# One input load moved from ScalarE's queue to SyncE's, and eight more idle matmuls at the start

### Which function is being tuned?

```python
xn = layernorm(x)                       # x: 4 x 1024 x 128, float32
# a complex decaying scan along the sequence, one decay and angle for each of 128 channels
y = (conv(xn, init * phazor**t) + last_conv * phazor**(t + 1)).real * gate
# a gated FFN, every operand rounded to FP4 in blocks of 16 with a scale
xq = fp4(xn)
h = silu(xq @ fp4(w_gate).T) * (xq @ fp4(w_up).T)      # 352 wide
out = x + y + fp4(h) @ fp4(w_down).T
```

### What does the change do?

The load of group 1 of x leaves ScalarE's program and stands in SyncE's, third, ahead of the three weight loads. `keep_warm` at the start runs 27 matmuls in place of 19. What is computed is the same.

```diff
@@ block.sync
             sp.dma_start(x_all[:, 0:2, :], x_tiles[0][:, 0:2, :]).then_inc(s_x[0], 16)
             sp.dma_start(x_all[:, 2:TG, :], x_tiles[0][:, 2:TG, :]).then_inc(s_x0b, 16)
+            sp.dma_start(x_all[:, TG:2 * TG, :], x_tiles[1]).then_inc(s_x[1], 16)
             for n in range(3):
                 sp.dma_start(w_raw[:, W_COLS[n]], w_in[:, W_COLS[n]]).then_inc(s_w[n], 16)
@@ block.scalar
             act.dma_start(par[:, :], params_in[:, :]).then_inc(s_par, 16)
-            act.dma_start(x_all[:, TG:2 * TG, :], x_tiles[1]).then_inc(s_x[1], 16)
             unit_matrix(0)
             decay_rate()
@@ block.tensor
             open_banks()
-            keep_warm(19, 0)
+            keep_warm(27, 0)
             round_first(0)
             round_weight(0)
```

### Where does the old version spend its time?

How to read it: one execution, slowest core, us unless ns; L and a number is a source line. 1 busy time by engine, 2 the same in 40 slices (tenths; PEclk the granted TensorE clock), 3 DMA queues, 4 the chain that set the end, 5 groups by cost and what they waited for, 6 DMA issues and landing times.

```text
span 117.9 us, 2343 instructions
## 1 busy us (share of the span) xinstructions
PE 108.4 (92%) x655; PEld 83.2 (71%) x655; DVE 103.9 (88%) x221; ACT 102.1 (87%) x226; POOL 101.0 (86%) x121
## 2 busy tenths in 40 slices
PE   0897779989989999999999999999999999999992
PEld 0896446646358577877685886787888787979791
DVE  0799999999999999999999999998999899999500
ACT  4499978989999999999999789989988699579860
POOL 4679999895899999999999999999899999999000
DMA  3992000000000000020002000200020001020212
GB/s 95 342 375 97 3 0 0 3 0 8 0 0 0 0 0 6 0 89 0 0 0 97 0 3 0 81 8 0 6 89 0 0 30 59 6 83 6 78 36 67
DMA packets 3467, 4.90 MB, mean 42 GB/s; under 512 B 512, under 2 KB 1664, under 8 KB 3456
## 3 DMA queue, kind: packets, MB, share of 16 engines
q1 hardware_dynamic: 3168, 4.51, 10.8%
q10 hardware_dynamic: 288, 0.27, 0.8%
HBM read 2.67 MB, written 2.10 MB: 40 GB/s over the span
## 4 chain that ended last, share of the span: by engine, by line
PE 73%; ACT 9%; DVE 9%; issue 3%; DMA 3%; ACTq 0%; DVEq 0%
PE ps_o L1313 17%; PE ps_g L1245 15%; PE ps_u L1264 14%; PE ps_h L1283 9%; PE ps_u L1271 7%; DMA x_all<-x_in 3%; PE ps_o L1302 3%; ACT xn L811 3%; PE ps_x L1216 3%; PE ps_x L1230 2%; DVE bn L1532 1%; DVE ps_u L1696 1%; DVE ps_u L1605 1%; ACT silu L855 1%; ACT xbig L832 1%
## 5 line engine op out<-in xcount | busy, mean ns | idle before, releaser
L1245 PE MATMUL ps_g<-wg_T,xq_T 128*128 128x352 f32 x64 | 25.0, 472 | 1.8 <-ACT silu L855 1.2
L1313 PE MATMUL ps_o<-wd_T,hq_T 128*128 128x128 f32 x174 | 23.1, 276 | 0.0
L1313 PEld LDWEIGHTS ps_o<-wd_T,hq_T 128*128 128x128 f32 x174 | 21.6, 192 | 1.9 <-issue 0.4
L1264 PE MATMUL ps_u<-wu_T,xq_T 128*128 128x352 f32 x64 | 22.5, 464 | 0.0
L861 ACT COPY hq_T<-ps_h 128x384 f32<-128x384 f32 x32 | 15.4, 481 | 3.4 <-PE ps_h L1283 3.4
L1283 PE MATMUL ps_h<-ident,hq 128*128 128x128 f32 x96 | 15.9, 275 | 0.3 <-ACT hq_T L861 0.2
L855 ACT ACTIVATE silu<-ps_g 128x352 f32<-128x352 f32 x32 | 15.0, 468 | 1.1 <-PE ps_g L1245 0.7
L1696 DVE TENSOR_TENSOR ps_u<-silu,ps_u 128x704 f32<-128x704 f32 (+1 forms) x17 | 14.3, 842 | 1.4 <-PE ps_u L1264 1.3
L1264 PEld LDWEIGHTS ps_u<-wu_T,xq_T 128*128 128x128 f32 x64 | 11.3, 190 | 5.3 <-DVE hq L1743 1.0
L1735 DVE TENSOR_TENSOR ps_u<-ps_u,inv 128x704 f32<-128x704 f32 (+1 forms) x17 | 14.5, 852 | 0.4
L1743 DVE TENSOR_TENSOR hq<-ps_u,den 128x704 f32<-128x704 f32 (+1 forms) x16 | 13.4, 840 | 1.6 <-PE ps_u L1271 1.4
(11 more groups left out here) (168 smaller groups left out, 245.1 us busy)
## 6 DMA issues: line engine op xcount, KB each, us to landing
out<-x_all SPq DMA_DIRECT2D x7, 256.0 KB, 2.0
x_all<-x_in SPq DMA_DIRECT2D x6, 256.0 KB, 4.7
w_raw<-w_in SPq DMA_DIRECT2D x2, 192.0 KB, 3.7
x_all<-x_in SPq DMA_DIRECT2D x2, 128.0 KB, 2.5
x_all<-x_in ACTq DMA_DIRECT2D x1, 256.0 KB, 3.4
out<-x_all SPq DMA_DIRECT2D x4, 64.0 KB, 1.5
w_raw<-w_in SPq DMA_DIRECT2D x1, 176.0 KB, 4.1
par<-params_in ACTq DMA_DIRECT2D x1, 3.5 KB, 2.4
```

The lines of the kernel that those rows point to most:

```text
L1245: pe.matmul(ps_g[:, 0:I], x_cols(t), wg_T[:, :], start=True, stop=True).then_inc(s_gate, 1)
L1264: pe.matmul(slot(q)[:, j, 0:I], x_cols(t), wu_T[:, :], start=True, stop=True).then_inc(s_up, 1)
L1313: m = pe.matmul(out_cols(t), hq_T[t % NHT][:, c * P:(c + 1) * P], wd_T[:, c, :], start=False, stop=(c == NCH - 1), skip_group_check=True)
```

### How long did it take before?

| | before |
|---|---|
| median of the timed runs | 120.22 us |
| time of the profiled execution | 120.49 us |
| its span, first to last instruction | 117.9 us |
| PE busy | 108.4 us (92%) |
| DVE busy | 103.9 us (88%) |
| ACT busy | 102.1 us (87%) |
| POOL busy | 101.0 us (86%) |
| HBM traffic | 2.67 MB read, 2.10 MB written |
| chain that ended last | PE 73%, ACT 9%, DVE 9%, issue 3%, DMA 3% |

### Did it help?

The edit cost 0.62% of the run time.

The changed kernel takes 120.81 us (median of 13 runs, 120.04 to 121.63), the kernel before 119.85 us (13 runs, 119.62 to 120.49). The ratio is 1.0062, with a 95% interval of 1.0042 to 1.0083: slower by 0.62%, or 0.74 us (0.0062 x 119.85). The two medians stand 0.96 us apart, the two means 0.77 us. The changed kernel also scatters more, over 1.59 us for 0.87.

A forecast was written before the change was run, and what follows sets the result against it. The prediction took the opening's chain of dependent steps (group 1's load, VectorE, TensorE's roundings) as the bound, with the added matmuls the larger term: 120.2 + 0.45 = 120.6 us, range 119.6 to 121.4.

The forecast's parts named there:

- VectorE's scale_weight(0) waiting for TensorE: At the opening, VectorE's scale_weight(0) starts at 12.2 to 12.3 us instead of 11.78, after TensorE's longer batch: 0.45 us lost.
- the added matmuls end near 11.7 us: TensorE's warming batch at the start: 16 more records cost about 1.8 us, the batch starting about 0.4 us earlier.
- scale_weight(0) starts 0.5 to 0.6 us after round_first: In the opening, round_weight(0) follows round_first and is done some 0.5 us later; VectorE's scale_weight(0) then starts at 12.2 to 12.3.
- ScalarE without the load starts TensorE about 0.4 us earlier: At the start, ScalarE no longer issues a 0.45 us load before its table load and unit matrix, which TensorE's first matmul awaited.
- group 1 lands within 0.3 us of before: Moved load of x: starts 0.4 us later but no longer shares the engines with the weights, so lands within 0.3 us.
- the added matmuls buy no speed: TensorE after the first batch: short float32 records already run at their fast pace with 19 matmuls, so no gain.
- a loss at the start is seldom won back: Whole kernel: TensorE is busy nearly all of the time later, so what the opening loses is seldom regained.
- The other side, 119.5 us by an earlier start of two engines: Opening: ScalarE and TensorE start 0.4 us earlier, bringing group 1 and the opening's tail forward; chance of faster by over 0.5% 0.17.

### Why was the prediction right, and where steps of it were wrong?

The forecast was 120.6 us, slower by 0.45 us, with the cost laid on the eight matmuls; measured were 120.81 us and a slowdown of 0.62%, 0.74 us. The side was right, and the matmuls are one of two causes. The other, the later load, was put at nothing, and the loss was sized too small. Its place, VectorE's scale_weight(0) waiting for TensorE, was right in the traces where the matmuls set the time, three of five.

**The main cause.** The change lets two things arrive late at the same point, and each execution pays for the later one. One is the operand that TensorE rounds, behind the late load of group 1; the other is the end of the warming batch. Five traces of the changed kernel, in us (the fifth tile is VectorE's first work on group 1; the operand, which TensorE's round_first rounds, is ready where ScalarE's xbig ends; scale_weight(0) needs what TensorE rounds next; it and the first product of the FFN are VectorE's, by their starts; the last column is the start of the last piece of the chain that ended last). The execution traced before counts 120.49 us, but its span, 117.9 us, is like those of the runs of 119.7 to 119.9 us, so the traces are compared by moments inside the span:

| profiled time | fifth tile starts | operand ready | batch ends | scale_weight(0) | first product | last piece |
|---|---|---|---|---|---|---|
| before, 120.49 | 4.58 | 10.86 | 10.37 | 11.78 | 17.88 | 115.68 |
| 120.19 | 5.09 | 11.26 | 11.37 | 12.18 | 18.28 | 116.02 |
| 120.33 | 5.26 | 11.43 | 11.24 | 12.35 | 18.45 | 116.26 |
| 120.64 | 5.10 | 11.27 | 12.03 | 12.62 | 18.73 | 116.50 |
| 120.99 | 4.67 | 10.83 | 12.17 | 12.75 | 18.86 | 116.64 |
| 120.94 | 5.28 | 11.45 | 11.94 | 12.52 | 18.63 | 116.40 |

In the first two the load sets the time: the chain that ended last begins with it, before and in the first of them:

```profile
1.16 3.39 DMA x_all<-x_in
...
17.88 0.90 DVE ps_u L1696
```

```profile
1.64 3.43 DMA x_all<-x_in
...
18.28 0.90 DVE ps_u L1696
```

In the last three the chain runs through the batch. The first product starts 0.40, 0.57, 0.85, 0.98 and 0.75 us later than before, 0.71 us on average, and the last piece of the chain 0.68 us later on average, close to the measured 0.74 us. Five traces are few for so close a match.

How much is owed to each depends on which is taken first. Where the load sets the time, the first product starts 7.02 us after the operand is ready (before, and in the first two traces); so the late operand by itself would cost 0.40, 0.57, 0.41, -0.03 and 0.59 us, 0.39 us on average, and the batch adds 0.32 us on top. Where the batch sets it, the product starts 6.69 to 6.70 us after the batch's end. By that the batch by itself would cost an estimated 0.18, 0.05, 0.85, 0.98 and 0.75 us, 0.56 us on average, and the load adds 0.15 us.

Each part alone agrees. With only the load moved, the one traced run at full clock had scale_weight(0) 0.54 us late and took 120.43 us. With only the matmuls added, the operand was not late and TensorE started 0.49 us later than in the changed kernel; the kernel took 121.18 us against 119.78. One test did not bear it out: the changed kernel with 23 matmuls in place of 27 took 120.76 to 120.92 us in its three runs at full clock, no less. In the one that was traced a weight load also came late, and the operand was ready after the batch's end.

**That the added matmuls end near 11.7 us: right on average, and too simple.** The batch was priced at one fixed length. It ended at 11.24 to 12.17 us, 11.75 on average. The 54 records took 7.53 to 8.46 us; the kernel before had 6.17 us for its 38, and with only the load moved the same 38 took 6.66. That the average fits the price, taken from a single trace and a later batch, is partly luck. The windows show where the lengths differ: in each trace the batch begins at 6 to 9 records a microsecond and goes on at 11 or 12, and what moves is when the pace changes. In the first trace of the changed kernel it had changed at 7 us, in the 120.99 us one at about 8 (columns: window, PE busy and records, granted clock, DMA share, GB/s):

```profile
6.00:7.00 1.00, 1.00 (x8) 1.00 0.73 170
7.00:8.00 1.00, 1.00 (x12) 1.00 0.96 367
```

```profile
6.00:7.00 1.00, 1.00 (x6) 1.00 0.90 307
7.00:8.00 1.00, 1.00 (x7) 1.00 1.01 354
8.00:9.00 1.00, 1.00 (x10) 1.00 0.97 367
9.00:10.00 1.00, 1.00 (x12) 1.00 1.01 387
```

The granted clock in these rows is 1.00 (2.4 GHz) throughout, so the change of pace is seen in the records alone, and no row here shows its cause. The Trainium skill ("TensorE: Matmul & The Clock Gate", Part 1, "What's actually happening") says that TensorE starts at the slower clock and that how many matmuls run slow differs between runs of one kernel. The traces agree with the second half, in that the same 54 records took 7.53 to 8.46 us; the first half no row here shows, as the granted clock reads 1.00 from the start.

**That scale_weight(0) starts 0.5 to 0.6 us after round_first: too short.** The sum let round_first start near 11.7 us and scale_weight(0) at 12.2 to 12.3. But the trace before already had 0.79 us between the two starts (10.99 and 11.78), and the five traces have 0.74 to 0.78. Round_first started at 11.40 to 12.01 us, 11.72 on average, as forecast, and scale_weight(0) 0.70 us later than before on average. That is most of the gap between the forecast 0.45 us and the measured 0.74.

**That ScalarE without the load starts TensorE about 0.4 us earlier: right.** TensorE's first matmul moved from 3.39 to 2.90 us.

**That group 1 lands within 0.3 us of before: wrong; this is the step whose mechanism failed.** It was issued 0.48 us later, and the hope was that less competition would win that back. The fifth tile started 0.09, 0.51, 0.52, 0.68 and 0.70 us later than before. In the first trace the load took 3.43 us from the start of its issue, for 3.39 before: nothing was won back. Nor does the traffic show a gain: between 3 and 4 us the kernel before moved data at 346 GB/s, the changed one in its first trace at 139 (same columns as above, before and then after):

```profile
3.00:4.00 1.00, 0.61 (x7) 1.00 1.00 346
```

```profile
3.00:4.00 1.00, 1.00 (x9) 1.00 0.77 139
```

In the trace where group 1 was only 0.09 us late the same window showed 300 GB/s. When the two half loads of group 0 were made one, so that group 1 was issued at 1.16 us again, VectorE no longer waited for it. The Trainium skill ("DMA: Bandwidth & Descriptors", "Issuing engines are not separate DMA queues") says that issuing from several engines saves only the issue time on the sequencer, usually small beside the transfer itself. The traces agree, with 0.42 to 0.45 us an issue beside 3.4 us for the load, but here that time stood at the head of the kernel's chain, on both engines.

**That the added matmuls buy no speed: right beside the load in its old place, doubtful beside the moved one.** In the kernel before, with 19 matmuls, the 24 timed runs with a listed clock had a mean granted clock of 0.999 or more, and the slowest of all 37 took 120.49 us. With only the load moved, three of four runs fell to 0.86 to 0.986 and took up to 131.34 us; with one load for group 0 and 19 matmuls it was three of ten. TensorE there ends its batch earlier and idles 1.15 to 1.16 us ahead of round_first, where it idled 0.63 us before. In the 41 runs of the changed kernel with a listed clock, with 27 matmuls, the mean was never under 0.999. So beside the moved load the extra matmuls go with a clock that holds. It is not shown in which stretch the clock falls, since no run with a fallen clock was traced, nor is the gap shown to be its cause: the one-load kernel with 27 matmuls had one run of five at 0.953, and 23 matmuls one of four at 0.986.

**That a loss at the start is seldom won back: right.** Of 0.40, 0.57, 0.85, 0.98 and 0.75 us at the first product, 0.34, 0.58, 0.82, 0.96 and 0.72 us were still there at the last piece of the chain. The spans are 0.5 to 1.3 us longer than before; the rest of that lies behind the last piece, in two traces above all (2.56 and 2.80 us of tail for 2.22), and was not followed up.

**The other side, 119.5 us by an earlier start of two engines.** The earlier start was real, 0.5 us, but it made nothing faster than before. Where the chain ran through the load, the load's own issue had moved the other way; where it ran through the batch, the earlier start went into the longer batch. It did hold the cost down: with the matmuls added and no earlier start, scale_weight(0) came 1.26 us late, in the five traces 0.40 to 0.97.

### What carries over to other kernels?

A load that the first chain of waits hangs on belongs at the front of some queue: when a load moves to a busier queue, count the issues ahead of it (0.48 us here) before counting what the old queue gains, and ask which other loads it pushes back. Where two things meet at one point, work out when each arrives with the whole change in, and take the later one, execution by execution. The costs made one at a time, 0.54 us (load) and 1.26 us (matmuls, at scale_weight(0)), did not add up when made together, as the moved load also started the matmuls 0.49 us earlier. One trace of an execution from the fast end of the scatter showed only one of the two causes, and only traces of slower executions showed the other.

### What did the runs show of the hardware that was not expected?

- The same 54 warming records took 7.53 to 8.46 us, by when the pace went from 6 to 9 to about 12 records a microsecond, while the granted clock in the rows read 1.00.
- In two kernels whose traced run had TensorE idle for some 1.15 us between its first batch and its first useful work, six of 14 runs had a mean granted clock of 0.86 to 0.986 and were 1.5 to 11.6 us slower than the kernel before. In the kernel before, with 0.63 us, none of 24 did. But two runs with no such gap in their kernel's trace fell too (0.953 and 0.986), so the gap is not shown to be the cause.
- With group 0 as one load, the small parameter load, issued at an unchanged 0.72 us on the other queue, was first used at 3.56 and 3.57 us, for 3.15 to 3.24 in the nine traces with two half loads, and in one trace it headed the chain that ended last.
- The traffic had a dip between 3 and 4 us (131 to 174 GB/s for 346) in six of seven traces where group 1 was third on SyncE's queue; in the seventh it was 300. What makes the dip was not tried.
